# Order of the query tiles in three passes of fused differential attention on eight cores

### What is the reference?

```python
xn = _layernorm(x)
q = _rope((x @ Wq).reshape(b, s, H, 2 * D))      # on xn; H = 16 heads, D = 128
k = _rope((x @ Wk).reshape(b, s, KVH, 2 * D))    # KVH = 4
v = (x @ Wv).reshape(b, s, KVH, D)
energy = jnp.einsum('bqhad,bkhad->bahqk', qd, kd)
energy = jnp.where(causal, NEG, energy)
scores = jax.nn.softmax(energy / np.sqrt(D), axis=-1)
diff = scores[:, 0] - lam * scores[:, 1]
diff = jax.nn.softmax(jnp.where(causal, NEG, diff), axis=-1)
att = jnp.einsum('bhqv,bvhd->bqhd', diff, v)
att = att * jax.lax.rsqrt(jnp.mean(att * att, -1) + EPS) * rms_w * (1.0 - LAM_INIT)
s = att.reshape(b, s, E) @ Wo
# FFN on xn: Hadamard transform, 8-bit activations, ternary weights
h = jnp.square(jax.nn.relu(hbitlinear(xn, w_up, 8)))
g = _silu(hbitlinear(h, w_down, 8))
out = x + s * g
```

### What was edited?

The first pass goes from qt = 15 down to 0, the second from 0 up to 15, and the third from 15 down to 0. Since the output projection follows the third pass, output rows are computed and written from the last 128 rows to the first. The loads of queries, gates and rows, the stores of the normed heads, and the reading back of these follow the new order. The deal of the down projection is the same formula over the new list of tiles.

```diff
@@ up projection, preload of queries
                 for i in range(2):
                     e.dma_start(out=un[f"qb{i}"][:, :].rearrange("p (c t) -> p c t", c=8),
                                 in_=g["qT_h"][:, 0:8 * T].rearrange("p (c t) -> p c t", c=8)[
-                                    :, :, 512 * i:512 * (i + 1)]).then_inc(pre, 16)
+                                    :, :, 512 * (3 - i):512 * (4 - i)]).then_inc(pre, 16)
@@ attention
-        tiles = ([(4 * gr + hh, qt) for gr in range(2) for qt in range(16) for hh in range(4)]
-                 + [(8 + hh, qt) for qt in range(16) for hh in range(8)])
+        tiles = ([(hh, 15 - r) for r in range(16) for hh in range(4)]
+                 + [(4 + hh, r) for r in range(16) for hh in range(4)]
+                 + [(8 + hh, 15 - r) for r in range(16) for hh in range(8)])
...
                     if b < 8:
-                        nc_, col, at = 2, 8 * (b // 4) + 2 * j, 512 * (b % 4)
+                        nc_, col, at = 2, 8 * (b // 4) + 2 * j, 512 * (3 - b if b < 4 else b - 4)
                     else:
-                        nc_, col, at = 4, 16 + 4 * j, 256 * (b - 8)
+                        nc_, col, at = 4, 16 + 4 * j, 256 * (15 - b)
...
                 def store_att(m):
-                    gr, qt = place(m)
+                    gr, r = place(m)
+                    qt = 15 - r if gr == 0 else r
...
                 def heads_in(qt):
...
-                    m = 16 + qt
-                    e.wait_ge(ast[m % 2], 16 * (m // 2 + 1))
+                    for m in (qt, 31 - qt):
+                        e.wait_ge(ast[m % 2], 16 * (m // 2 + 1))
                     e.dma_start(out=attO[qt % 2][:, 0:8, :],
-                                in_=att_h[qt, :, :, :]).then_inc(al[qt % 2], 16)
+                                in_=att_h[15 - qt, :, :, :]).then_inc(al[qt % 2], 16)
...
@@ gate_in, rows_in, rows_out
-                    t, ch = n // 4, CH[n % 4]
+                    t, ch = 15 - n // 4, CH[n % 4]
...
                 def gated(n):
-                    t = n // 4
+                    t = 15 - n // 4
```

### What did one profiled run look like?

How to read it: one execution, slowest core, us unless ns; L and a number is a source line. 1 busy time by engine, 2 the same in 40 slices (tenths; PEclk the granted TensorE clock), 3 DMA queues, 4 the chain that set the end, 5 groups by cost and what they waited for, 6 DMA issues and landing times. The chain is left out here.

```text
span 3022.6 us, 46790 instructions; the slowest of 8 cores (2990.8 to 3022.6 us)
## 1 busy us (share of the span) xinstructions
PE 2575.1 (85%) x13265; PEld 1234.4 (41%) x13504; DVE 1950.9 (65%) x3052; ACT 1781.6 (59%) x3051; POOL 719.9 (24%) x1186
## 2 busy tenths in 40 slices
PE   4899899999996998897886878997898757888776
PEld 2444344444443443342332334544454434444443
DVE  4488468777772348595788655654665347887764
ACT  5523244444442666665663346996798536799991
POOL 0000100000000222121210114433532345554333
PEclk9999999999998999898998889999999869999999
DMA  4556698887843554452633548979877689999976
GB/s 159 139 181 206 184 273 248 235 233 217 232 129 98 144 166 115 145 171 85 192 110 90 187 153 162 184 166 177 169 170 157 150 165 204 197 199 193 186 164 165
DMA packets 475325, 521.53 MB, mean 173 GB/s; under 512 B 340657, under 2 KB 382002, under 8 KB 455490
## 3 DMA queue, kind: packets, MB, share of 16 engines
q0 software_dynamic: 82736, 274.84, 35.1%
q1 hardware_dynamic: 392338, 243.69, 33.1%
HBM read 367.43 MB, written 102.76 MB: 156 GB/s over the span
## 5 line engine op out<-in xcount | busy, mean ns | idle before, releaser
L1551 ACT ACTIVATE eb<-psE 128x1024 bf16<-128x1024 f32 (+7 forms) x768 | 588.2, 773 | 231.2 <-PE psE L1467 223.1
L642 PE MATMUL psP<-xn,pw 128*128 128x512 bf16 x2509 | 552.8, 380 | 9.5 <-PEq L287 6.8
L906 PE MATMUL psU<-uxq,upw 128*128 128x512 bf16 x2002 | 481.7, 392 | 21.2 <-DMA uxq<-xq_h 18.3
L1495 PE MATMUL psD<-dn,aK 128*128 128x512 fp8e4 x1600 | 427.1, 390 | 24.0 <-DMA aK<-K_h 24.0
L642 PEld LDWEIGHTS psP<-xn,pw 128*128 128x128 bf16 x2560 | 251.1, 98 | 310.8 <-issue 10.7
L906 PEld LDWEIGHTS psU<-uxq,upw 128*128 128x128 fp8e4 x2048 | 206.2, 101 | 324.7 <-issue 127.0
L1516 PE MATMUL psD<-wo,attO 128*128 128x512 bf16 x976 | 274.3, 384 | 40.1 <-DVE ogt L1645 25.5
L1560 ACT ACTIVATE P<-eb,R 128x128 bf16<-128x128 bf16 (+15 forms) x256 | 304.9, 1192 | 5.6 <-DVE eb L1605 5.5
L1463 PE MATMUL psE<-kg,qb 128*128 128x512 bf16 (+3 forms) x899 | 260.4, 350 | 54.4 <-ACT eb L1551 38.3
L666 ACT COPY Xs<-psP 64x512 f32<-64x512 f32 x160 | 93.1, 582 | 280.2 <-DVE qkst L700 199.8
L1322 POOL TENSOR_TENSOR eb<-eb,tri_s 128x128 bf16<-128x128 bf16 x256 | 120.6, 471 | 469.4 <-ACT eb L1551 464.4
(11 more groups left out here) (178 smaller groups left out, 4242.8 us busy)
## 6 DMA issues: line engine op xcount, KB each, us to landing
wst<-wffn POOLq DMA_DIRECT2D x32, 1024.0 KB, 7.6
w<-wffn SPq DMA_DIRECT2D x32, 1024.0 KB, 9.5
wsm<-wffn SPq DMA_DIRECT2D x32, 1024.0 KB, 9.2
upw<-w_h SPq DMA_DIRECT2D x128, 256.0 KB, 3.6
uw<-wffn POOLq DMA_DIRECT2D x128, 256.0 KB, 3.7
aK<-K_h POOLq DMA_DIRECT2D x29, 1024.0 KB, 7.7
pw<-wkq POOLq DMA_DIRECT2D x20, 1024.0 KB, 17.1
xt<-x SPq DMA_DIRECT2D x16, 1024.0 KB, 5.7
```

The source lines that it names most:

```text
L642: op = e.matmul(psP[n % NP][:, :], wst[u % 3][:, ec, (i // 4) * 128:(i // 4 + 1) * 128], xn[:, ec, (i % 4) * 512:(i % 4 + 1) * 512], start ...
L906: op = e.matmul(psU[n % 3][:, :], upw[n % 4][:, f, :], xq[:, f, :], start=(f == 0), stop=(f == 15))
L1495: op = e.matmul(psD[n % 2][:, :], K2[v % 2][:, k, :], un[f"dn{eh}{k // 16}"][:, k % 16, :], start=(k == 0), stop=(k == 31))
L1551: e.activation(eb[c][t % (4 - c)][:, b * 128:(b + nb) * 128], psE[c][:, 0:nb * 128], AF.Exp, scale=ISQ, accum_out=Za[:, a:a + 1]).then_inc ...
```

### How long did it take before?

| | us |
|---|---|
| median of 3 runs | 3012.0 |
| lowest and highest | 3011.14, 3012.74 |
| profiled execution, its own time | 3024.12 |
| its span (core 6, the slowest) | 3022.6 |
| spans of the eight cores | 2990.8 to 3022.6 |
| PE busy | 2575.1 (85%) |
| DVE busy | 1950.9 (65%) |
| ACT busy | 1781.6 (59%) |
| POOL busy | 719.9 (24%) |

### What was expected?

ScalarE was taken to bound heavy tiles and hide TensorE's fill, TensorE's fill and transfers to bound light ones. Terms of +27, -10, -4, -13 and -5 sum to -5 us, giving 3007 us, between 2980 and 3036.

### Faster or slower?

The edit hardly moved the run time (+0.43%).

Fast runs of the changed kernel took 3020.7, 3023.8, 3025.1 and 3027.1 us; the kernel before, measured beside it, had its fast runs at 3009.3 to 3012.7 us. The ratio after to before is 1.0043, interval 1.0025 to 1.0060. (The chip has executions in which the cores of one die show a lower granted clock and take some per cent longer; they are left out of all ratios, and where some cores alone are compared, it is over executions in which their clock is not the lower one.)

What follows compares the result with a forecast made beforehand.

Steps and rivals of the forecast that it cites:

- Heavy tiles, +27 us: Third pass's first 24 tiles, now the heaviest: four more slice loads of down groups under heavy tiles, 6.75 us each, +27 us.
- Slice loads dearer in the new order: Last eight down groups: nearly all their slice loads under heavy tiles, before about four; 6.75 us per group, +27 us.
- "A transpose wait": Among the light tiles at the third pass's head: a transpose wait that heavier tiles would hide, perhaps -4 us.
- Light tiles, -10 us: 24 third-pass light tiles, moved from the down to the output projection: 4.0 us each becomes 3.6 us, -10 us.
- The deal, -13 us: First two passes: heavy tiles get more fill by weight, so these lose about 60 matmuls of 0.215 us, -13 us.
- The last tile, -5 us: End of the third pass: the last tile's exponentials shrink from 6.07 to under 2 us, -5 us.
- The way named as the strongest to the slower side: Slice loads stall all heavy tiles with fill, the shorter deal gains nothing: about 3025 us; slower was given 0.35.

### Why was the prediction wrong?

The prediction was 3007 us, faster by 5 us. It added up a charge on the heavy tiles, a gain of the light ones, a smaller deal of fill to the first two passes and a shorter end. The kernel became slower by 0.43%, about 13 us on 3012.

**The main cause.** In the third pass the 24 heaviest tiles (each attends to 14 to 16 blocks of 128 keys) moved from its end, under the output projection, to its head, under the end of the down projection. At the end ScalarE set their pace: it was busy 119.69 of 120 us, with 8 output matmuls a tile fitting into TensorE's gaps, and 24 tiles took 135.9 us. At the head the same tiles share the time with 15 down matmuls a tile, the loads of the K slices that they multiply, and the last four loads of output weights, and they take 184.6 us, +48.7, with ScalarE idle 50 of 190 us on the slowest core. The light tiles that moved to the end give back only 23.3 us (100.9 to 77.6 for 24), and the third pass as a whole is 24.1 us longer. What comes before it returns less than that: the first two passes are 28.1 us shorter and the first of their tiles starts 7.1 us later, 21.0 us net by one profile of the kernel before, and 11.6 by another that is the same program up to there. With only the third pass turned the kernel is slower by 0.29% (0.10 to 0.49); with only the first pass turned it is level (0.9991, 0.9975 to 1.0006). With the down projection ended before the heavy tiles these take 153.6 us instead of 184.6, and eight of them 45.7 us where neither down matmuls nor those loads ran beside them.

What the third pass pays can be split by kernels that leave one thing out. Without the last eight slice loads its first 24 tiles take 19.2 us less in the new order and 5.4 less in the old: +13.8. With the old deal of down matmuls, 92 fewer under these tiles, they take 12.6 us less. Without the four weight loads they take 8.8 us less in the new order and 11.6 in the old: -2.8. Together that is 23.6 of the 24.1 us. The parts were never taken away together, so that they add up is seen, not tested. Of the 28.1 us that the first two passes gain, 18.5 come from the deal. For the other 9.7 two causes are on record and not parted: the slice loads cost 23.1 us there in the old order and 13.4 in the new, and turning the first pass alone gains 13 to 17 us.

Point by point:

- **Heavy tiles, +27 us: the step that failed.** The prediction charged them only with four more slice loads of 6.75 us on the chain, and held that such tiles hide TensorE's fill. The exchange cost them 48.7 us. They hide 8 output matmuls a tile, not 15 down matmuls: with the slice loads taken out, TensorE was busy 48.15 of 53 us and eight tiles still took 53.3 us, where their pace before, 6.05 us each, makes 48.4. That the 92 matmuls moved here cost 12.6 us stood in no term.
- **Slice loads dearer in the new order: the right sign, too large.** The trace before had them on the chain, but what counts is the difference. Taken out of the changed kernel they save 32.6 us between tiles 112 and 152, taken out of the kernel before 28.5: 4 us dearer by stages, and some 9 by the mean span of four cores (37 against 28 us), not 27. Before, they already stalled the heavy tiles 112 to 127 of the second pass (113.9 us there, 90.8 without them); much of that cost only moved past tile 128.
- **"A transpose wait" that heavier tiles would hide, -4 us: not settled.** The wait of the kernel before is this piece of its chain (start us, us, what), at its tile 128, with slice, query and two weight loads in flight:

```profile
2405.19 20.93 DMA PT<-P
```

The chain after has no such wait in tiles 128 to 143, but one of 23.13 us later, beside the last four weight loads. Those loads cost 11.6 us over tiles 128 to 151 in the old order and 8.8 in the new, so the heavy tiles did not hide them either. The Trainium skill, DMA: Bandwidth & Descriptors, under "Issuing engines are not separate DMA queues", says that transfers started by SyncE and by GpSimd end up on the same 16 engines and interleave. The trace agrees, as SyncE's queue spent 35.14 us on four transposes while GpSimd's loads ran.
- **Light tiles, -10 us: right way, too small.** They ran at 4.2 us each at the head (100.9 for 24) and run at 3.2 us at the end (77.6 for 24), where 3.6 was forecast from tiles one step heavier. That is -23.3 us. Most of it, 17.0 us, is what the slice loads and the four weight loads had cost them at the head (5.4 and 11.6).
- **The deal, -13 us: right for the first two passes, a little small.** It moved 92 matmuls, not about 60, and undoing it gave back 18.5 us there. But the same matmuls were not free where they went: net of the 12.6 us they are worth 5.9.
- **The start.** The first tile is now a heavy one, and its second exponential comes 7.1 us later, behind the first exponentials of three heavy tiles. This stood in no term. With only the first pass turned it came at 1796.4 us, with only the third turned at 1789.1.
- **The last tile, -5 us: did not come.** From the second exponential of the last tile to the end it was 64.4 us and is 67.0. That stretch waits for stores that free the row buffers, not for attention. The chain after, from 2940 us (start us, us, what):

```profile
2963.14 5.24 DMA out<-aob
...
2969.50 4.12 DMA out<-aob
...
2974.77 3.83 DMA out<-oxt
...
2980.29 4.19 DMA out<-oxt
```

Before, the chain was the same from here on:

```profile
2962.55 5.94 DMA out<-aob
...
2969.62 4.23 DMA out<-aob
...
2975.00 4.69 DMA out<-oxt
```

Store after store, 3.4 to 5.9 us each in the two kernels, until the last rows: a lighter last tile shortens nothing.

- **The range, 2980 to 3036 us,** held the time. The way named as the strongest to the slower side, slice loads that stall the heavy tiles and a deal that gains nothing, with 3025 us, came close in time, in part by luck: the heavy tiles were stalled, but the deal did gain, and other terms made up for it.

What stays open: why the slice loads weigh some 9 us more in the new order by whole times and only 4 by the stages around them, and how much of the gain before the third pass comes from the order of the first. With only the first pass turned, and the deal as it was, tiles 0 to 127 were 16.6 us shorter than in the one profile of the kernel before, and 13.2 than in the other.

### What carries over to other kernels?

When two kinds of tile change places, price both at both places with everything that runs beside them, and count a cost only by the difference between the two orders: a stall seen on the chain before may cost nearly the same after. A tile bound by one engine hides fill only up to the gap on the other; here 8 matmuls a tile fitted and 15 did not. Loads that fill needs cost more under heavy tiles than under light ones (in the kernel before, 23.1 us under tiles 112 to 127 and 5.4 under tiles 128 to 151), but taking fill away from the heavy tiles only to put it into earlier passes did not pay: 12.6 us gained, 18.5 lost. And the tail should be looked up in the chain before anything is credited to it.

### What was not expected of the hardware?

- The four 1 MB weight loads cost about 10 us whether the tiles beside them take 5 or 8 us each (11.6 and 8.8 us over 24 tiles). That they cost no more where the transposes are fourteen to sixteen blocks wide was not foreseen.
- Heavy tiles do not need TensorE's full clock when there is no fill: at a mean granted clock of 0.92, between the levels 1.2 and 2.4 GHz, eight of them took 45.7 us, as quickly as at 1.00 under the output projection (46.3 us).
